# Expert shares spread over the partitions by a DMA broadcast through DRAM instead of four selection matmuls per group

### What does this kernel compute?

```python
def _L0_ffn_ref(x, Wg, bg, W1, b1, W2, b2, Ws1, bs1, Ws2, bs2):
    gate_logits = jnp.einsum('sbd,de->sbe', x, Wg) + bg
    weights, selected = jax.lax.top_k(gate_logits, K)
    weights = jax.nn.softmax(weights.astype(jnp.float32), axis=-1)
    onehot = jax.nn.one_hot(selected, E, dtype=weights.dtype)
    comb = jnp.einsum('sbk,sbke->sbe', weights, onehot)
    h = jax.nn.relu(jnp.einsum('sbd,edf->sbef', x, W1) + b1)
    y = jnp.einsum('sbef,efd->sbed', h, W2) + b2
    out = jnp.einsum('sbe,sbed->sbd', comb, y)
    hs = jax.nn.relu(jnp.einsum('sbd,df->sbf', x, Ws1) + bs1)
    shared = jnp.einsum('sbf,fd->sbd', hs, Ws2) + bs2
    out = out + 1.0 / K * shared
    return out
...
x = x + _L0_ffn_ref(_layernorm(x, axis=-1)[None], ...)[0]
```

### Which lines change?

Every share now goes by way of DRAM. The transposes of the shares become 128 wide, so that the exact shares come out on partitions 32 to 39 of the gate bank; ScalarE copies them to SBUF (`comb_T`), the DMA queue stores them (8 rows of 2 KB) and loads them back twice, each time broadcast to 64 partitions, as one tile `share` of 128 partitions by 4 chunks by 512 (1 MB a group). `weigh` reads that tile. The four `spread` matmuls of a step, the table `pick_expert` and the instructions that build it are gone. In the orders of the engines, ScalarE does `hidden_high(0)` after `relu(2)` and `high(i + 1, 1)`; VectorE does `weigh(0)` after `low` of tile 1, and `low` of tile 2 before `weigh(2)`. The loads of `x64` and `proj` at the kernel's start share one semaphore.

```diff
@@ -108,6 +108,7 @@
     z = Sizes(t)
     gsum = nc.dram_tensor("gsum", [z.ZT * P, z.RW], F32, kind="Internal").ap()
     zbuf = nc.dram_tensor("zbuf", [z.NG * z.GN, z.D], F32, kind="Internal").ap()
+    shares = nc.dram_tensor("shares", [2, z.NE, z.GN], F32, kind="Internal").ap()
...
-    params_loaded, proj_loaded, x64_loaded = map(sem, ("params_loaded", "proj_loaded", "x64_loaded"))
+    params_loaded, few_loaded = map(sem, ("params_loaded", "few_loaded"))
...
-        sp.dma_start(x64[:], x[0:SEQ, :]).then_inc(x64_loaded, 16)
-        sp.dma_start(proj[:], t["L0_gnn_proj"].rearrange("(c p) d -> p c d", p=P)).then_inc(proj_loaded, 16)
+        sp.dma_start(x64[:], x[0:SEQ, :]).then_inc(few_loaded, 16)
+        sp.dma_start(proj[:], t["L0_gnn_proj"].rearrange("(c p) d -> p c d", p=P)).then_inc(few_loaded, 16)
...
-        dve.wait_ge(x64_loaded, 16)
+        dve.wait_ge(few_loaded, 32)
...
-        pe.wait_ge(proj_loaded, 16)
+        pe.wait_ge(few_loaded, 32)
...
         self.COMB = 32
+        self.EXACT = self.COMB
-        self.pick_expert = sb("pick_expert", [self.COMB, z.HC, P], F32R)
...
-        nc.gpsimd.memset(pick[0], 1.0)
-        po.then(nc.gpsimd.memset(pick[1], 1.0))
-        for k in range(2):
-            po.then(nc.gpsimd.affine_select(out=pick[k], in_=pick[k], compare_op=ALU.is_ge, fill=0.0,
-                                            base=k * NE * F, pattern=[[P, HC], [1, P]], channel_multiplier=-F))
-            last = nc.gpsimd.affine_select(out=pick[k], in_=pick[k], compare_op=ALU.is_ge, fill=0.0,
-                                           base=F - 1 - k * NE * F, pattern=[[-P, HC], [-1, P]],
-                                           channel_multiplier=F)
-        last.then_inc(tables, 1)
         nc.gpsimd.memset(square_sum[:], 0.0).then_inc(square_added, 1)
...
-        dve.wait_ge(tables, 3)
-        nc.vector.tensor_copy(ew.expert_no[:], iota_i[:])
-
-        o.then(nc.vector.tensor_tensor(ew.pick_expert[:], pick[0], pick[1], ALU.add))
+        dve.wait_ge(tables, 2)
+        o.then(nc.vector.tensor_copy(ew.expert_no[:], iota_i[:]))
...
-    comb = sb("comb", [P, GT, NE])
     comb_high = sb("comb_high", [P, GT, NE], F32R)
-    comb_in = sb("comb_in", [P, GT, COMB])
+    comb_in = sb("comb_in", [P, GT, P])
+    comb_T = sb("comb_T", [EXACT + NE, GN])
+    comb = comb_in[:, :, EXACT:EXACT + NE]
+    share = sb("share", [P, HC, GN])
...
             if next_group(z, i, 3):
                 load_z(i + 3, (r + 1) % 2)
+            spread_shares(i, r % 2)
             if not isinstance(i, int) or i > 0:
                 store(i - 1, (r - 1) % 4)
+
+        def spread_shares(i, s):
+
+            width = sum(group_tiles(z, i))
+            sp.wait_ge(comb_T_ready, i + 1)
+            sp.dma_start(shares[s, :, 0:width], comb_T[EXACT:EXACT + NE, 0:width]).then_inc(share_saved, 16)
+
+            wait_unless_first(sp, product_ready, HC * i)
+            sp.wait_ge(share_saved, 16 * i + 16)
+            for e in range(2):
+                sp.dma_start(share[e * HALF:(e + 1) * HALF, :, 0:width],
+                             shares[s].rearrange("(c e) n -> e c n", e=2)[e, :, 0:width].partition_broadcast(HALF)
+                             ).then_inc(share_loaded, 16)
...
             act.wait_ge(comb_transposed, i + 1)
-            nc.scalar.activation(hid_high[0:COMB, s, SH, 0:width], gate_bank[0:COMB, 0:width], ACT.Copy
-                                 ).then_inc(comb_ready, 1)
+            nc.scalar.activation(hid_high[0:COMB, s, SH, 0:width], gate_bank[0:COMB, 0:width], ACT.Copy)
+
+            wait_unless_first(act, share_saved, 16 * i)
+            nc.scalar.activation(comb_T[EXACT:EXACT + NE, 0:width], gate_bank[EXACT:EXACT + NE, 0:width], ACT.Copy
+                                 ).then_inc(comb_T_ready, 1)
             if more:
                 layernorm(i + 1, (r + 1) % 4)
                 high(i + 1, 1 - s, 0)
-            hidden_high(0)
             relu(2)
             if more:
                 high(i + 1, 1 - s, 1)
+            hidden_high(0)
             hidden_high(1)
             if more:
                 high(i + 1, 1 - s, 2)
...
                 dve.wait_ge(relu_ready, HC * i + c + 1)
-                dve.wait_ge(weights_spread, HC * i + c + 1)
+                dve.wait_ge(share_loaded, 32 * (i + 1))
 
                 wait_unless_first(dve, hid_low_ready, HC * i + c - 1)
                 nc.vector.tensor_tensor(product[:, c % 2, 0:width], relu_out[:, c, 0:width],
-                                        spread_bank[:, 0:width], ALU.mult).then_inc(product_ready, 1)
+                                        share[:, c, 0:width], ALU.mult).then_inc(product_ready, 1)
...
             output(i - 1, (r - 1) % 4, 2)
-            weigh(0)
             if more:
                 low(i + 1, 1 - s, 0)
+                low(i + 1, 1 - s, 1)
+            weigh(0)
             weigh(1)
+            output(i - 1, (r - 1) % 4, 3)
             if more:
-                low(i + 1, 1 - s, 1)
-            output(i - 1, (r - 1) % 4, 3)
+                low(i + 1, 1 - s, 2)
             weigh(2)
             if more:
-                low(i + 1, 1 - s, 2)
                 low(i + 1, 1 - s, 3)
                 assert so.n == BY_STEP, so.n
             weigh(3)
...
-        def spread(i, s, c):
-
-            width = sum(group_tiles(z, i))
-            if c == 0:
-                pe.wait_ge(comb_ready, i + 1)
-            wait_unless_first(pe, product_ready, HC * i + c)
-            nc.tensor.matmul(spread_bank[:, 0:width], pick_expert[:, c, :], hid_high[0:COMB, s, SH, 0:width],
-                             start=True, stop=True).then_inc(weights_spread, 1)
...
             expert_chunk(i, s, 1)
             pe.wait_ge(comb_in_ready, i + 1)
             for tile, n in enumerate(tiles):
-                last = nc.tensor.transpose(gate_bank[0:COMB, tile * P:tile * P + n], comb_in[0:n, tile, :],
+                last = nc.tensor.transpose(gate_bank[:, tile * P:tile * P + n], comb_in[0:n, tile, :],
                                            ident[0:n, 0:n])
             last.then_inc(comb_transposed, 1)
             output(i - 1, 1 - s, 2)
-            spread(i, s, 0)
             if more:
                 y_transposes(i + 1, 0)
             expert_chunk(i, s, 2)
-            spread(i, s, 1)
             if more:
                 y_transposes(i + 1, 1)
             output(i - 1, 1 - s, 3)
-            spread(i, s, 2)
             if more:
                 y_transposes(i + 1, 2)
                 y_transposes(i + 1, 3)
             expert_chunk(i, s, 3)
-            spread(i, s, 3)
```

More of the change, by code:

```diff
@@ L126, in gnn_moe_kernel @@
         with ExitStack() as scope:
-            experts(nc, scope, z, t, bank, ident, bn2_rows, ew, zbuf, out)
+            experts(nc, scope, z, t, bank, ident, bn2_rows, ew, zbuf, shares, out)
 def edges_and_statistics(nc, scope, z, t, bank, ident, node_affine, attn_rows, bn1, gsum):
@@ L919, in convolution @@
     b_conv = h[0:1, 0, :]
-    pick = [relu_out[0:COMB, k, :].rearrange("p (c m) -> p c m", c=HC) for k in range(2)]
     z_square = sb("z_square", [P, 2, D])
@@ L1368, in in_fours, with experts @@
         step(i, i % 4)
-def experts(nc, scope, z, t, bank, ident, bn2_rows, ew, zbuf, out):
+def experts(nc, scope, z, t, bank, ident, bn2_rows, ew, zbuf, shares, out):
     def sb(name, shape, dt=F32):
@@ L1379, in experts @@
     x = t["x"]
-    HALF, SH, CH, COMB = ew.HALF, ew.SH, ew.CH, ew.COMB
+    HALF, SH, CH, COMB, EXACT = ew.HALF, ew.SH, ew.CH, ew.COMB, ew.EXACT
     w_in_high, w_in_low, w_out_high, w_out_low = ew.w_in_high, ew.w_in_low, ew.w_out_high, ew.w_out_low
-    b_hidden, expert_no, pick_expert = ew.b_hidden, ew.expert_no, ew.pick_expert
+    b_hidden, expert_no = ew.b_hidden, ew.expert_no
     assert NG % 4 == 0
@@ L1420, in experts @@
         sem, ("gate_done", "logits_ready", "shared_ready", "shared_high", "shared_low"))
[L1421 to L1426, removed]
+    logits_back, gap_ready, ratio_ready, comb_in_ready, comb_transposed = map(
+        sem, ("logits_back", "gap_ready", "ratio_ready", "comb_in_ready", "comb_transposed"))
+    hidden_done, relu_ready, product_ready, hid_high_ready, hid_low_ready = map(
+        sem, ("hidden_done", "hidden_relu_ready", "product_ready", "hid_high_ready", "hid_low_ready"))
+    comb_T_ready, share_saved, share_loaded = map(sem, ("comb_T_ready", "share_saved", "share_loaded"))
     out_done, out_ready = sem("out_done"), sem("out_ready")
     t_bank, hid_bank, out_bank = bank[0:2], bank[2:4], bank[4:6]
-    gate_bank, spread_bank = bank[6], bank[7]
+    gate_bank = bank[6]
     logits_rows = gate_bank[:, 0:GT * NE].rearrange("p (t e) -> p t e", t=GT)
```

### What did one profiled run look like?

The page is one execution under the profiler, slowest core; times in us unless marked ns, Lnnn a source line. Parts: engine busy times, 40 slices in busy tenths (PEclk is TensorE's granted clock), DMA queues, the critical chain, the costliest instruction groups (busy, mean ns, idle before and its releaser), DMA issues. The chain is left out here.

```text
span 1566.3 us, 18481 instructions
## 1 busy us (share of the span) xinstructions
PE 1335.0 (85%) x5155; PEld 860.2 (55%) x5155; DVE 1028.2 (66%) x2690; ACT 642.8 (41%) x1065; POOL 704.0 (45%) x588
## 2 busy tenths in 40 slices
PE   5699975666665299999999289999999999999998
PEld 2311222222222077777776257777777777777776
DVE  4598854555553388888886567766677666776652
ACT  2277633223332256565664133343333433334431
POOL 2166577777776233333334335333444343443321
PEclk9699988887888599999999579999999999999999
DMA  9599767777776766565653413222322222332111
GB/s 356 218 269 263 264 109 134 131 121 131 130 131 108 200 179 221 186 216 186 217 177 118 164 54 108 82 81 83 121 102 99 80 80 108 107 107 74 41 54 42
DMA packets 109516, 221.36 MB, mean 141 GB/s; under 512 B 14384, under 2 KB 14540, under 8 KB 108702
## 3 DMA queue, kind: packets, MB, share of 16 engines
q1 hardware_dynamic: 91550, 178.69, 33.5%
q0 software_dynamic: 17920, 42.12, 15.0%
HBM read 137.05 MB, written 83.72 MB: 141 GB/s over the span
## 5 line engine op out<-in xcount | busy, mean ns | idle before, releaser
L824 PE MATMUL bank<-edge_h,same 128*128 128x512 f32 x320 | 196.1, 771 | 117.1 <-ACT edge_h L450 117.1
L1528 POOL TENSOR_TENSOR hid_low<-work,hid_high 128x512 fp32r<-128x512 f32 (+1 forms) x80 | 108.2, 1353 | 255.4 <-ACT hid_high L1567 255.4
L1060 POOL TENSOR_TENSOR square_sum<-square_sum,z_square 128x512 f32<-128x512 f32 (+1 forms) x79 | 110.1, 1394 | 219.1 <-ACT z_square L1102 219.1
L824 PEld LDWEIGHTS bank<-edge_h,same 128*128 128x128 f32 x320 | 75.8, 248 | 236.6 <-ACT edge_h L450 120.5
L1799 PE MATMUL bank<-y_high,w_in_high 128*128 128x512 f32 (+1 forms) x400 | 165.6, 414 | 1.4 <-DVE y_low L1662 1.4
L1836 PE MATMUL bank<-w_out_high,hid_high 128*128 128x512 f32 (+1 forms) x395 | 159.2, 403 | 0.2 <-issue 0.2
L388 POOL DMA_INDIRECT gsum<-rows_out,scatter_at x80 | 128.8, 1610 | 67.7 <-DMA gsum<-rows_out,scatter_at 49.8
L1799 PE MATMUL bank<-y_low,w_in_high 128*128 128x512 f32 (+1 forms) x400 | 157.8, 394 | 0.0
L1799 PE MATMUL bank<-y_high,w_in_low 128*128 128x512 f32 (+1 forms) x400 | 157.8, 394 | 0.0
L1836 PE MATMUL bank<-w_out_high,hid_low 128*128 128x512 f32 (+1 forms) x395 | 155.9, 395 | 0.0
L1836 PE MATMUL bank<-w_out_low,hid_high 128*128 128x512 f32 (+1 forms) x395 | 155.7, 394 | 0.0
(11 more groups left out here) (257 smaller groups left out, 2799.4 us busy)
## 6 DMA issues: line engine op xcount, KB each, us to landing
wq_wk<-in_x SPq DMA_DIRECT2D x39, 512.0 KB, 4.3
sum_in<-gsum SPq DMA_DIRECT2D x19, 1032.0 KB, 9.3
x_in<-in_x SPq DMA_DIRECT2D x19, 1024.0 KB, 7.4
zbuf<-z_rows SPq DMA_DIRECT2D x19, 1024.0 KB, 5.3
z_in<-zbuf SPq DMA_DIRECT2D x19, 1024.0 KB, 5.2
rows<-in_x SPq DMA_DIRECT2D x19, 1024.0 KB, 5.2
out<-rows SPq DMA_DIRECT2D x19, 1024.0 KB, 4.3
gsum<-rows_out SPq DMA_DIRECT2D x5, 2064.0 KB, 22.2
```

The lines of the kernel that those rows point to most:

```text
L824: last = nc.tensor.matmul(bank[2 * s + b][:], same[:, r, a, b * P:(b + 1) * P], edge_h[:, s, a, :], start=(a == 0), stop=(a == 1))
L1060: nc.gpsimd.tensor_tensor(square_sum[0:n, :], square_sum[0:n, :], z_square[0:n, tile % 2, :], ALU.add).then_inc(square_added, 1)
L1528: nc.gpsimd.tensor_tensor(hid_low[:, s, c, 0:width], product[:, c % 2, 0:width], hid_high[:, s, c, 0:width], ALU.subtract).then_inc(hid_lo ...
```

### What were the times without the change?

| | |
|---|---|
| median of 3 runs | 1577.16 us (1576.82 to 1577.47) |
| profiled execution, its span | 1566.3 us |
| TensorE matmul busy (PE) | 1335.0 us, 85% of the span |
| VectorE busy (DVE) | 1028.2 us, 66% |
| ScalarE busy (ACT) | 642.8 us, 41% |
| GpSimd busy (POOL) | 704.0 us, 45% |
| expert stage | first `spread` at 918.5 us, last at 1550.8 us |
| one step, 1105 to 1138 us | PE 33.00 of 33.00 us, DVE 22.78, ACT 12.71, POOL 13.66; granted clock 1.00; DMA share 0.27 |

### Faster or slower?

New time over old: 1.0174, so slower.

| | before | after |
|---|---|---|
| median of 4 runs | 1576.99 us (1575.66 to 1577.47) | 1602.58 us (1597.64 to 1613.08) |
| ratio after / before | | 1.0174, 95% interval 1.0137 to 1.0211 |
| span of the profiled execution | 1566.3 us | 1603.5 us |
| TensorE busy | 1335.0 us, 85% | 1303.8 us, 81% |
| GpSimd busy | 704.0 us, 45% | 688.4 us, 43% |

The kernel takes 1.7% longer. TensorE has less to do and takes longer. Of the 37.2 us between the two spans, 11.9 lie ahead of the first expert matmul and 25.3 in the expert stage.

A forecast was written before the change was run, and what follows sets the result against it. TensorE, which alone ran the chain of waits, was taken as the bound: 1577 - 38 (matmuls) + 1.5 (transposes) + 15 (orders) + 6 (GpSimd crowding) + 3 (last round trip) = about 1565 us, range 1548 to 1590 us.

The forecast's parts named there:

- The four selection matmuls: On TensorE's chain of waits in each expert step: removing them saves 1.9 us a step, 38 us over 20 steps.
- wider transposes: Share transposes on TensorE: four full ones cost 0.51 us against 0.44, giving back 1.5 us in all.
- The new orders lengthen the loop: VectorE and ScalarE work after the last transposes ends at 4.5 us; TensorE waits some 0.8 us a step, 15 us.
- The load takes 5.2 us: Load of the shares back from DRAM in each step: 1 MB taken to need 5.2 us.
- The shares are wanted 10.5 us after their transposes: Deadline for the shares in each step: 10.5 us after the share transposes, so the round trip comes just in time.
- The round trip, forecast at 9.5 us: Shares through DRAM: two copies 1.2 us, store at most 2.2, load 5.2, about 9.5 with issues; last step exposes 3 us.
- GpSimd's low parts crowd the weighing of chunk 2: VectorE's weighing of chunk 2 in each step is slowed by GpSimd: 0.3 us a step, 6 us added.
- The strongest way to a slower kernel: Broadcast rereads the same DRAM rows: trip 2 to 3 us longer, 19 us per microsecond beyond slack, about 1600 us; slower 0.20.

### Why was the prediction wrong?

The prediction said 1565 us, faster by 12. The kernel takes 1602.58 us, a ratio of 1.0174 (1.0137 to 1.0211). The main cause is that the shares, sent through DRAM and back, reach VectorE 1.9 us too late in a step: their megabyte is loaded as two transfers to 64 partitions each. With the whole round trip taken away and all else kept, the kernel took 1547.6 us, 53 us less (47 to 59) than the 1600.6 us that the ratio gives beside the kernel before in those runs (1573.2 us). With the round trip kept and a megabyte of different data loaded in one transfer to 128 partitions it took 1549.0 us, while the same data in two transfers to 64 partitions took 1601.0 us. With a quarter of the bytes in the two loads it took 1546.5 us.

Point by point:

- **The four selection matmuls, said to be worth 38 us less 1.5 us for wider transposes: right in kind, too small.** Without round trip and new orders, with the wider transposes kept, the kernel took 1529.2 us, 44 us less than before, where the forecast had 36.5. The chain of waits puts 0.42 us on such a matmul, but from the last matmul ahead of it to the first behind it 0.75 us passed in the timeline (starts at 1118.59 and 1119.34), where two ordinary ones start 0.23 us apart: 0.52 us each.
- **The new orders lengthen the loop by 0.8 us a step, 15 us: right, if a little small.** Without the round trip TensorE still waited 0.77 us in each of 17 steps and 2.79 us in the first, and putting the old orders back gained 18.4 us.
- **The load takes 5.2 us: the first step that failed.** The price was that of a 1 MB load of x, one transfer to 128 partitions. The two half loads ran at 203 and 217 GB/s with the DMA engines full, against 408 GB/s for a load of x, and the second landed 7.4 us after the first was issued (6.8 us on the chain). The Trainium skill says this in the page "SBUF — State Buffer", sections "Door 1: The DMA port swizzle" and "Can I just issue two DMAs to hit both halves?": 64 partitions reach 8 of the 16 ports on the DMA side, 196 GB/s against 328 at 1 MB, and two transfers to the two halves don't add up. The traces agree: 203 and 217 GB/s inside the half loads, 410 GB/s inside the single load to 128 partitions, and 5.3 us for the same bytes in one transfer.
- **The shares are wanted 10.5 us after their transposes: the second step that failed, and the larger.** No row stood behind that figure. VectorE's order brings it to the weighing after 8.5 us, in the runs where nothing was late. About half of the difference is the change's own gain: low of tile 1, right behind which the first weighing now stands, started 9.0 us after the share transposes ended before the change, and 7.9 us in the run with the single load, because two of the removed matmuls (0.52 us each) had stood between. The round trip, forecast at 9.5 us, took 10.4: 1.6 us more for the load, 0.7 less for the store. So the shares came 1.9 us too late, where the forecast had 1.0 us to spare: 2.0 us of that miss are the deadline, 0.9 the trip.
- **How the delay reaches TensorE was not in the forecast.** ScalarE takes the two high copies of the weighed chunks ahead of the high copy of y for tile 2, so a late first weighing delays that copy. After the change it started 1.95 us after the last transposes of y began, against 0.69 before and 0.64 with the single load: 1.3 us. The weighing of chunk 2, behind which ScalarE and VectorE take the last tile of y, then took 0.65 us more (next point). Together that is the 2 us by which TensorE's wait grew, from 0.77 to about 2.75 us.
- **GpSimd's low parts crowd the weighing of chunk 2, 0.3 us a step: right in kind, too small.** It took 1.44 us after the change and 0.79 in the run with the single load, and in both it ended about 0.55 us after GpSimd's low parts did (1154.48 against 1153.93 us, 1130.04 against 1129.50), so its length is set by how far they still had to go when it began. The page "SBUF — State Buffer" of the Trainium skill, section "SBUF: two separate sides", has the mechanism: a VectorE operation with both inputs in SBUF and a GpSimd one that reads SBUF share a port pair, and one waits for the other. The traces agree: low of tile 2, which reads PSUM and SBUF, took its usual 0.69 us (from 1152.43) beside the same work of GpSimd.
- **Not in the forecast: the clock.** Behind its waits of 2.65 to 3.1 us TensorE ran the next twelve matmuls slower in 11 of 18 steps, with a granted clock of 0.50 to 0.63 in the first microsecond of ten of them (in the very first such step it fell a little later). In the step at 1156 us it was 0.50 (1.2 GHz), and they took 4.40 us instead of 3.06. After waits of 0.77 us, in the run without the round trip, the granted clock stayed at 1.00 from 1100 to 1500 us.
- **The strongest way to a slower kernel was named with its time, 1600 us, and its size, a trip some microseconds over its slack. Its reason was wrong.** It blamed the broadcast for reading the same few DRAM rows. With 512 different rows in the same two half loads the kernel took 1601.0 us.
- **Ahead of the experts nothing changed.** The profiled execution after the change started its expert stage 11.9 us later, but the kernel before with the shared semaphore and the new DRAM tensor took 1573.1 us, a ratio of 1.0007 (0.9994 to 1.0019).

By the runs, 1573.2 us less 44 for the matmuls, plus 18.4 for the orders and 53 for the late shares, makes 1600.6 us. This closes by construction, since each term is the difference of two of these times. The check on the 53 us comes from the traces. From the first expert matmul to the end they have 689.3 us after the change and 637.1 us without the round trip, 52 us apart. In 17 steps the wait was about 2.8 us instead of 0.77, 34 us together (the first step's wait, 2.79 us, was the same in both); in 10 of these steps the twelve matmuls took 1.3 to 2.4 us longer, 15 us together; and what follows the last such wait was 2.6 us longer, where the last group's first weighing waits 3.03 us for its load.

Three things stay open. A load of the true shares to all 128 partitions in one transfer wasn't tried, so it isn't known what the changed kernel could reach with one. The run with the single load changed the number of transfers and the partitions of each together, so no run says which of the two makes the pair slow. And no run separated the lower clock from the wait that precedes it.

### What carries over to other kernels?

Price a transfer by a row of the same form, partitions included, and not by its bytes: two loads to 64 partitions moved 203 and 217 GB/s where one to 128 moved 408 and 410. When an operand moves off the bottleneck engine onto a round trip, take the time at which the waiting engine first gets to its wait as the deadline, then follow every in-order queue behind it, because the queue that breaks may be another engine's. And once the bottleneck engine starts to wait, ask whether the wait also costs it its clock.

### What did the runs show of the hardware that was not expected?

- Two loads of 512 KB to 64 partitions each landed 6.3 to 6.4 us after their issues (medians), one of 1 MB to 128 partitions after 5.3 us. Whether they read 8 rows 64 times or 512 different rows made 0.1 us of difference.
- The weighing of chunk 2, a VectorE multiplication of two SBUF operands, began while GpSimd worked on SBUF operands and ended 0.54 to 0.56 us after GpSimd did. This held in every step from 1050 to 1400 us, whether the weighing took 1.44 us (after the change) or 0.79 (with the single load).
- Two waits of nearly the same length were followed by different clocks (timeline of TensorE after the change; the first matmul behind each wait, then the stretches that follow):

```profile
1123.03 0.50 PE L1805 MATMUL bank<-y_high,w_in_high 128*128 128x512 f32 x1 [2.86 <-DVE y_low L1668]
...
1156.40 0.79 PE L1805 MATMUL bank<-y_high,w_in_high 128*128 128x512 f32 x1 [2.71 <-DVE y_low L1668]
```

```profile
1123.00:1126.00 3.00, 2.97 (x13) 2.45 (x14) 3.00 (x4) 0.63 (x1) 1.71 (x2) 1.00 0.58 147
...
1156.40:1157.50 1.10, 1.10 (x3) 0.91 (x4) 1.10 (x2) 0.43 (x1) 0.08 (x1) 0.50 0.08 15
```

The clock is the third number from the end: 1.00 (2.4 GHz) behind the first wait, 0.50 (1.2 GHz) behind the second, although the second wait is the shorter.
